# Routing by logits a step earlier, slots gathered with swapped operands, rows transposed earlier for the experts, mixture weights split inside the mixture

## The diff under test

In routing, TensorE takes unit t-1's logits before unit t's transposes. Each step of the search gets seven more products whose result nobody reads. GpSimd makes the split parts of the probabilities and widened constants. The one-hots lie with the expert innermost, the gathering has its two operands swapped (40 columns stationary, 128 moving), and its result is transposed back at the end. In the expert phase the next tile's transposes move from the third quarter of a tile to the first. The mixture's separate weight block goes; its weights come three transfers per expert through a ring of four buffers, ScalarE makes the high parts and GpSimd the low ones during the first tile.

```diff
-        def unit(t, nxt, there):
+        def unit(t, nxt, there, early):
             u = t % 2
+            logits = [("L", 1 - u)] if there else []
             s = [("LN1", (t + 1) % NX)] if nxt else []
-            return s + [("LN2", u, t % NX), ("T", u)] + ([("L", 1 - u)] if there else [])
-
-        pre, first = [("LN1", 0)], [s for t in range(NX) for s in unit(t, True, t > 0)]
-        body = [s for t in range(NX) for s in unit(t, True, True)]
-        turns, last = NU // NX - 2, [s for t in range(NX) for s in unit(t, t < NX - 1, True)] + [("L", 1)]
+
+            return s + (logits if early else []) + [("LN2", u, t % NX), ("T", u)] + ([] if early else logits)
+
+        def program(early):
+            pre, first = [("LN1", 0)], [s for t in range(NX) for s in unit(t, True, t > 0, early)]
+            body = [s for t in range(NX) for s in unit(t, True, True, early)]
+            last = [s for t in range(NX) for s in unit(t, t < NX - 1, True, early)] + [("L", 1)]
+            return pre, first, body, NU // NX - 2, last, []
...
-                run_units(pe, emit, kinds, pre, first, body, turns, last, [])
+                run_units(pe, emit, kinds, *program(True))
...
-        hi = sb("hi", [P, E, NB], BF16)
+        hi = sb("hi", [P, NB, E], BF16)
         lo_f = sb("lo_f", [P, E, NB])
-        lo1 = sb("lo1", [P, E, NB], BF16)
+        lo1 = sb("lo1", [P, NB, E], BF16)
+
+        iota1_e = sb("iota1_e", [P, P, E], BF16)
+        iotahi_e = sb("iotahi_e", [P, HI, E], BF16)
+        seqno_e = sb("seqno_e", [P, NB, E], BF16)
         pparts = [sb(f"pparts{n}", [P, NB, E], BF16) for n in range(3)]
         prest = [sb(f"prest{n}", [P, NB, E]) for n in range(2)]
-        hot_hi = sb("hot_hi", [P, NB, E, HI], BF16)
-        rhs = sb("rhs", [P, NB, E, PARTS, HI], BF16)
-        hot_lo = [sb(f"hot_lo{u}", [P, E, P], BF16) for u in range(2)]
+        hot_hi = sb("hot_hi", [P, NB, HI, E], BF16)
+        rhs = sb("rhs", [P, NB, PARTS, HI, E], BF16)
+        hot_lo = [sb(f"hot_lo{u}", [P, P, E], BF16) for u in range(2)]
+        slots = sb("slots", [W, E * P])
...
+            @block.gpsimd
+            def _(pool):
+                nc.gpsimd.tensor_copy(iota1_e[:, :, :], iota1[:, :].unsqueeze(2).to_broadcast([P, P, E])).then_inc(s_wide, 1)
+                nc.gpsimd.tensor_copy(iotahi_e[:, :, :], iotahi[:, :].unsqueeze(2).to_broadcast([P, HI, E])).then_inc(s_wide, 1)
+                nc.gpsimd.tensor_copy(seqno_e[:, :, :], seqno[:, :].unsqueeze(2).to_broadcast([P, NB, E])).then_inc(s_wide, 1)
+
+                pool.wait_ge(s_prob, 1)
+                left, n_part = prob, 0
+                for n in range(3):
+                    nc.gpsimd.tensor_copy(pparts[n][:, :, :], left[:, :, :]).then_inc(s_parts, 1)
+                    n_part += 1
+                    if n < 2:
+                        pool.wait_ge(s_parts, n_part)
+                        nc.gpsimd.tensor_tensor(prest[n][:, :, :], left[:, :, :], pparts[n][:, :, :], ALU.subtract).then_inc(s_parts, 1)
+                        n_part += 1
+                        pool.wait_ge(s_parts, n_part)
+                        left = prest[n]
...
+                act.wait_ge(s_used, NB)
+                nc.scalar.activation(slots[:, 0:512], lps[0][0:W, :], ACT.Copy).then_inc(s_kept, 1)
...
                     nc.tensor.matmul(kps[:, 0:1], alike[:, :], cnt[:, :], start=True, stop=True).then_inc(s_tot, 1)
+
+                    for _ in range(7):
+                        nc.tensor.matmul(tps[1][:, 0:P], ident, ident, start=True, stop=True)
...
-                        mm = nc.tensor.matmul(lps[0][:, W * e:W * e + W], hot_lo[u][:, e, :],
-                                              rhs[:, bass.ds(b, 1), e, :, :].rearrange("p a n h -> p (a n h)"),
-                                              start=(first and e == 0), stop=last, skip_group_check=True)
+                        mm = nc.tensor.matmul(lps[e // 4][0:W, P * (e % 4):P * (e % 4) + P],
+                                              rhs[:, bass.ds(b, 1), :, :, e].rearrange("p a n h -> p (a n h)"), hot_lo[u][:, :, e],
+                                              start=(first and e % 4 == 0), stop=last, skip_group_check=True)
...
+                pe.wait_ge(s_kept, 2)
+                for e in range(E):
+                    mm = nc.tensor.transpose(tps[0][:, W * e:W * e + W], slots[:, P * e:P * e + P], ident[0:W, 0:W])
+                mm.then_inc(s_disp, 1)
...
+                over = lambda t: t.unsqueeze(2).to_broadcast([P, NB, HI, E])
+                dve.wait_ge(s_wide, 3)
+                seq(nc.vector.tensor_tensor(hot_hi[:, :, :, :], iotahi_e[:, :, :].unsqueeze(1).to_broadcast([P, NB, HI, E]), over(hi[:, :, :]), ALU.is_equal))
+                hot = hot_hi[:, :, :, :]
+                nc.vector.tensor_scalar(rhs[:, :, 0, :, :], hot, pcol[:, 0:1], None, ALU.mult)
+                nc.vector.tensor_tensor(rhs[:, :, 1, :, :], hot, over(seqno_e[:, :, :]), ALU.mult)
+                dve.wait_ge(s_parts, 5)
                 for n in range(3):
-                    seq(nc.vector.tensor_copy(pparts[n][:, :, :], left[:, :, :]))
-                    if n < 2:
-                        seq(nc.vector.tensor_tensor(prest[n][:, :, :], left[:, :, :], pparts[n][:, :, :], ALU.subtract))
-                        left = prest[n]
-                wide = lambda t: t[:, :, :].unsqueeze(3).to_broadcast([P, NB, E, HI]).rearrange("p b e h -> p (b e) h")
-                seq(nc.vector.tensor_tensor(hot_hi[:, :, :, :], iotahi[:, :].unsqueeze(1).unsqueeze(1).to_broadcast([P, NB, E, HI]),
-                                            hi[:, :, :].rearrange("p e b -> p b e").unsqueeze(3).to_broadcast([P, NB, E, HI]), ALU.is_equal))
-                hot = hot_hi[:, :, :, :]
-                nc.vector.tensor_scalar(rhs[:, :, :, 0, :], hot, pcol[:, 0:1], None, ALU.mult)
-                nc.vector.tensor_tensor(rhs[:, :, :, 1, :], hot, seqno[:, :].unsqueeze(2).unsqueeze(2).to_broadcast([P, NB, E, HI]), ALU.mult)
-                for n in range(3):
-                    ins = nc.vector.tensor_tensor(rhs[:, :, :, 2 + n, :], hot, pparts[n][:, :, :].unsqueeze(3).to_broadcast([P, NB, E, HI]), ALU.mult)
+                    ins = nc.vector.tensor_tensor(rhs[:, :, 2 + n, :, :], hot, over(pparts[n][:, :, :]), ALU.mult)
                 seq(ins)
...
-                    nc.vector.tensor_tensor(hot_lo[u][:, :, :], iota1[:, :].unsqueeze(1).to_broadcast([P, E, P]),
-                                            lo1[:, :, bass.ds(b, 1)].to_broadcast([P, E, P]), ALU.is_equal).then_inc(s_hot, 1)
+                    nc.vector.tensor_tensor(hot_lo[u][:, :, :], iota1_e[:, :, :], lo1[:, bass.ds(b, 1), :].to_broadcast([P, P, E]),
+                                            ALU.is_equal).then_inc(s_hot, 1)
...
-                seq(nc.vector.tensor_copy(found[:, :, :, :].rearrange("p e n h -> p (e n h)"), lps[0][:, 0:E * W]))
+                nc.vector.tensor_copy(slots[:, 512:1024], lps[1][0:W, :]).then_inc(s_kept, 1)
+                dve.wait_ge(s_disp, 1)
+                seq(nc.vector.tensor_copy(found[:, :, :, :].rearrange("p e n h -> p (e n h)"), tps[0][:, 0:E * W]))
...
-                if k == TC - 2 and nxt_tile:
+
+                if k == 0 and nxt_tile:
                     s.append(("GT", (nt // 2) % 2, nt % 2))
...
-def load_moe_weights(nc, a, lows, highs):
...
-    load_split(nc, "moe_weights", parts, [])
...
-def moe_phase(nc, x_in, x_out, ident, gate_in, lows, highs, n_exp):
+def moe_phase(nc, x_in, x_out, ident, gate_in, weights, n_exp):
...
+        RING = 4
+        raw = [sb(f"w_raw{n}", [P, 3, D]) for n in range(RING)]
...
+                if not prev and e + 2 < X:
+                    s.append(("SPW", e + 2))
...
+        pre[4:4] = [("SPW", 1)]
+        pre[2:2] = [("SPW", 0)]
...
+                        wait(sp, s_wl, 3 * (e - RING + 1))
+                        for (full, _, _), src in zip(expert_weights(e), expert_sources(e)):
+                            sp.dma_start(full, src).then_inc(s_raw[e % RING], 16)
...
+                        for n, (full, high, low) in enumerate(expert_weights(e)):
+                            pool.wait_ge(s_wh, 3 * e + n + 1)
+                            nc.gpsimd.tensor_tensor(low.bitcast(F32R), full, high, ALU.subtract).then_inc(s_wl, 1)
...
+                        if "GU" not in wk.n or wk.n["GU"] < X:
+
+                            pe.wait_ge(s_wl, 3 * e + 3)
...
+                        act.wait_ge(s_raw[e % RING], 48 * (e // RING + 1))
+                        for full, high, _ in expert_weights(e):
+                            nc.scalar.activation(high.bitcast(F32R), full, ACT.Copy).then_inc(s_wh, 1)
...
-            load_moe_weights(nc, a, lows, highs)
-            moe_phase(nc, x5, a["out"], ident[:, :], a["L1_ffn_gate_w"], lows, highs, E1)
+        moe_phase(nc, x5, a["out"], ident[:, :], a["L1_ffn_gate_w"],
+                  [(a[f"L1_ffn_w_{n}"], a[f"L1_ffn_sw_{n}"]) for n in ("gate", "up", "down")], E1)
```

(56 more changed lines are left out.)

## What the kernel has to compute

```python
x = x + _L0_attn_ref(_layernorm(x), ...)
x = x + _L0_xattn_ref(_layernorm(x), ctx, ctx, mask, ...)
x = x + _L0_ffn_ref(_layernorm(x), ...)
x = x + _L1_attn_ref(_layernorm(x), ...)
x = x + _L1_xattn_ref(ctx, ctx, _layernorm(x), mask, ...)
x = x + _L1_ffn_ref(_layernorm(x), ...)

def _L0_ffn_ref(x, Ws, bs, W1, b1, W2, b2):
    k = int(CAPACITY_FACTOR * N / E)                 # 8192 / 8 = 1024
    route_prob = softmax(xf @ Ws + bs, axis=-1).T
    route_vals, routes = jax.lax.top_k(route_prob, k)
    xin = xf[routes]
    h = gelu(einsum('ekd,edf->ekf', xin, W1) + b1[:, None, :])
    out = (einsum('ekf,efd->ekd', h, W2) + b2[:, None, :]) * route_vals[..., None]
    final = zeros((N, D)).at[routes.reshape(-1)].add(out.reshape(-1, D))

def _L1_ffn_ref(x, gate_w, w_gate, w_up, w_down, sw_gate, sw_up, sw_down):
    scores = sigmoid(l2norm(xf) @ l2norm(gate_w).T)
    topk_scores, topk_idx = jax.lax.top_k(scores, 8)
    combine = ...                                    # kept scores over their sum
    y = einsum('neh,ehd->ned', silu(xf @ w_gate) * (xf @ w_up), w_down)
    return einsum('ned,ne->nd', y, combine) + silu(xf @ sw_gate) * (xf @ sw_up) @ sw_down
```

## Where the time went without the edit

| | |
|---|---|
| time, median of 3 runs | 4792.45 us (4790.08 to 4792.87) |
| the profiled execution | 4789.17 us, span 4787.5 us |
| TensorE (PE) busy | 4268.2 us, 89% |
| VectorE (DVE) busy | 3217.4 us, 67% |
| ScalarE (ACT) busy | 2168.5 us, 45% |
| GpSimd (POOL) busy | 1521.9 us, 32% |

### Profiler output for the unedited kernel

The page is one execution under the profiler, slowest core; times in us unless marked ns, Lnnn a source line. Parts: engine busy times, 40 slices in busy tenths (PEclk is TensorE's granted clock), DMA queues, the critical chain, the costliest instruction groups (busy, mean ns, idle before and its releaser), DMA issues. The chain is left out here.

```text
span 4787.5 us, 113351 instructions
## 1 busy us (share of the span) xinstructions
PE 4268.2 (89%) x39304; PEld 3763.5 (79%) x39304; DVE 3217.4 (67%) x11544; ACT 2168.5 (45%) x5400; POOL 1521.9 (32%) x1492
## 2 busy tenths in 40 slices
PE   5999999999799997527899787999959999999999
PEld 4999999999688886525888676888848888888887
DVE  4555555555577775377777586999857777777776
ACT  2656656556577774101222243888713323323232
POOL 2222222222455554102555354888730000000000
PEclk9999999999999998556999898999979999999999
DMA  2000000000122122201332211222220000000000
GB/s 74 25 23 20 23 23 20 25 21 16 58 64 65 59 59 78 96 0 56 80 89 56 56 67 60 75 79 79 68 71 18 10 19 10 19 10 19 10 14 10
DMA packets 185563, 206.11 MB, mean 43 GB/s; under 512 B 17648, under 2 KB 171648, under 8 KB 185216
## 3 DMA queue, kind: packets, MB, share of 16 engines
q1 hardware_dynamic: 165856, 160.84, 11.1%
q0 software_dynamic: 19456, 41.96, 3.5%
HBM read 144.01 MB, written 58.72 MB: 42 GB/s over the span
## 5 line engine op out<-in xcount | busy, mean ns | idle before, releaser
L407 POOL TENSOR_TENSOR xattn_prob<-xattn_prob,xattn_nmax 128x512 f32<-128x512 f32 x512 | 529.6, 1051 | 314.4 <-DVE xattn_nmax L587 314.4
L587 DVE CUSTOM_DVE_ANT_0 xattn_prob<-xattn_s,xattn_maskadd 128x128 f32<-128x128 f32 x2048 | 453.3, 283 | 21.4 <-PE xattn_s L464 10.2
L874 ACT ACTIVATE attn_prob<-attn_prob,attn_nmax 128x128 f32<-128x128 f32 x1024 | 397.1, 397 | 17.8 <-DVE attn_nmax L914 17.8
L2254 ACT ACTIVATE moe_hT<-moe_h 128x512 fp32r<-128x512 f32 x272 | 172.0, 632 | 502.9 <-DVE moe_h L2341 502.9
L2356 DVE SCALAR_TENSOR_TENSOR moe_acc<-moe_d,moe_comb,moe_acc 128x256 f32<-128x256 f32 x960 | 396.7, 475 | 0.0
L548 ACT ACTIVATE xattn_probT<-xattn_t 128x512 f32<-128x512 f32 x512 | 306.4, 598 | 188.0 <-PE xattn_t L472 183.1
L772 POOL TENSOR_TENSOR attn_prob<-attn_prob,attn_rinv 128x512 f32<-128x512 f32 x256 | 260.0, 1042 | 402.2 <-DVE attn_rinv L920 402.2
L2219 PE MATMUL moe_d<-wdown_high,moe_hT 128*128 128x256 f32 x1088 | 311.9, 287 | 33.6 <-DVE moe_acc L2356 33.2
L538 ACT ACTIVATE xattn_prob<-xattn_prob 128x512 f32<-128x512 f32 x512 | 322.3, 630 | 26.1 <-POOL xattn_prob L407 26.1
L472 PE MATMUL xattn_t<-ident,xattn_prob 128*128 128x128 f32 x2048 | 324.6, 281 | 4.9 <-ACT xattn_probT L548 4.5
L2343 DVE TENSOR_TENSOR moe_hT_lo<-moe_h,moe_hT 128x512 fp32r<-128x512 f32 x272 | 188.3, 692 | 190.0 <-ACT moe_hT L2254 190.0
(11 more groups left out here) (351 smaller groups left out, 13429.8 us busy)
## 6 DMA issues: line engine op xcount, KB each, us to landing
xattn_cs<-ctx SPq DMA_DIRECT2D x64, 256.0 KB, 3.1
x_after_xattn<-xattn_xout SPq DMA_DIRECT2D x128, 128.0 KB, 2.1
expert_w_full<-L_ffn_W SPq DMA_DIRECT2D x16, 1024.0 KB, 6.6
attn_xs<-x SPq DMA_DIRECT2D x32, 256.0 KB, 2.7
attn_xres<-x SPq DMA_DIRECT2D x64, 128.0 KB, 2.1
x_after_attn<-attn_xout SPq DMA_DIRECT2D x64, 128.0 KB, 1.7
xattn_xs<-x_after_attn SPq DMA_DIRECT2D x32, 256.0 KB, 3.1
xattn_maskraw<-mask_Bx1xSxS_ik SPq DMA_DIRECT2D x64, 128.0 KB, 2.5
```

Of the source, the lines that this page charges most:

```text
L407: nc.gpsimd.tensor_tensor(prob[g][:, hs, :], prob[g][:, hs, :], nmax[g][:, hs].unsqueeze(2).to_broadcast([P, 4, P]), ALU.subtract).then_in ...
L587: nc.vector.tensor_tensor_reduce(out=prob[g][:, head, :], in0=s_ps[g % 2][head // 4][:, P * (head % 4):P * (head % 4) + P], in1=maskadd[u] ...
L874: nc.scalar.activation(prob[g][:, head, :], prob[g][:, head, :], ACT.Exp, scale=-1.0, bias=nmax[g][:, head:head + 1], accum_out=rsum[g][:, ...
```

## On the chip

Faster: a run takes 1.7% less time than it did.

The changed kernel takes 4712.03 us (median of 4 runs, 4706.16 to 4718.99) against 4792.66 us: a ratio of 0.9833, 95% interval 0.9816 to 0.985. That is 80.6 us or 1.7% faster, where 149 us were forecast, and above the range of 4595 to 4690 us. At a margin of 2% it counts as the same time, to which the prediction gave a chance of 0.01. The profiled execution is the slowest of the four, 4718.99 us with a span of 4717.2 us, so the trace shows 70.3 us of the gain.

The account below looks back on a forecast made before the run. Three touched stages were taken as bound by chains with TensorE waiting or idle, so savings reach the end. 44 + 11 + 30 + 3 - 2 + 23 + 40 = 149 us gave 4643 us, 8 in 10 between 4595 and 4690.

Parts of the forecast that it names:

- The step that failed: Gathering into the slots: each of 64 blocks falls from 1.31 to perhaps 0.85 us, held by TensorE's wider products.
- that term: One-hots of the gathering's 64 blocks: contiguous 16-bit operands let VectorE take two elements per cycle, saving 30 us.
- Logits ahead of the transposes: 16 routing units: logits move beside VectorE's norms, a unit falls from 9.2 to 6.3 us, 44 us saved.
- Spare products in the search: Search steps in routing: a few slow steps while the clock is low, then slightly quicker ones, counted as zero.
- Ranks and one-hots: Before the gathering: five one-hot operations of 4.43 us save 11 us, probability parts leaving VectorE save 3 us.
- Experts: Expert phase: the 33.3 us wait for split rows goes, part returns as waits on VectorE's queue, 23 us saved.
- part of it returns: Expert phase: part of the removed 33.3 us comes back as later waits on VectorE's queue, leaving 23 us.
- Mixture: Mixture's start: 50.0 us of standstill around the weight block shrink to about 10, saving 40 us.
- The rival outcome: Whole kernel slower, some 4915 us: search, gathering blocks and first mixture tile cost more; chance of slower 0.02.
- The other two parts: Low clock costs the search 1.5 us in each of 30 steps (45); first mixture tile stalls on weights (60).

## Looking back

### Why the prediction was wrong

The main cause of the missing 69 us is the gathering into the slots. It was forecast 28 us shorter and came out 37.0 us longer (82.4 to 119.4 us), 65 us of difference. About 36 us of that is the cost of a layout: TensorE reads a moving operand whose neighbouring columns lie 16 bytes apart, at 0.229 us per product of 128 columns. The other 29 us did not come in any run: none brought the gathering more than 1.5 us below the 82.4 us it took before the change.

- **The step that failed.** The forecast had the gathering's block of eight products fall from 1.31 us to about 0.85, "held by TensorE's wider products". Over eight products that is 0.106 us each, the price of 128 columns at one a clock at the lower level of 1.2 GHz (0.107 us) and of nothing else. VectorE's half of the claim was right: laying the experts innermost took its one-hot from 1.22 to 0.69 us. But the layout that gives VectorE neighbouring elements scatters TensorE's columns over steps of 16 bytes, and the swap made the scattered operand the wide moving one, so a block took 1.83 us. With the step halved to 8 bytes and all else kept, the spacing of the products was 0.135 us, the gathering about 36 us shorter and the kernel at 4673.06 us in place of 4712.03. With the moving operand packed the kernel took 4686.6 us in one run, and TensorE's busy time in the gathering fell by 43 us. With only the operands put back the kernel took 4667.28 us, with the gathering 38.5 us shorter. With only the stationary operand packed the products stayed at 0.227 us. The Trainium skill, "Advanced Engine Details and Errata", section "SBUF Cachelines", says that the memory works in lines of 16 bytes and wants two accesses to a line for full speed; these runs agree, since 8 bytes were cheap and 16 were not. The page gives no size for the penalty.
- **The rest of that term.** Even without the scattering, the 30 us would not have come. At 8 bytes two blocks take 2.60 us against 2.62 before the change: 2.34 us of products and 0.26 at the turn of the loop. Columns are not what those 2.34 us are made of. In the loop products came 0.13 us apart with 40 columns moving as with 128, packed or 8 bytes apart, while ahead of the loop the first eight took 0.45 us before the change, with 40 columns, and 1.08 us with 128 packed ones, 0.11 us apart. The trace of the kernel before had this price: its sixteen products of two blocks took 2.22 us, so this loop would keep TensorE at about 1.24 us a block however fast VectorE's one-hot got (an estimate: half of those 2.22 us and of the 0.26 at the turn). With the operands put back and the one-hot at 0.69 us, the gathering took 80.9 us against 82.4. What sets the 0.13 us was not tried.
- **The clock.** During the gathering it is 0.50 in all of these kernels. With 80 spare products ahead it stood at 1.0 as the gathering began and fell within two microseconds, and the gathering kept its 117 us; the seven or so products at the upper level were 0.23 us apart as well. So a cold start is not the cause. The spare products ended 2.16 us before the gathering began, and whether that gap or the products let the clock fall was not tried; that 117 us of busy time did not raise it again is shown.
- **Logits ahead of the transposes.** Forecast 44 us, measured 43.0. The mechanism was right: TensorE's own series of 1.95 us of transposes, 0.69 of waiting for ScalarE's copy and 3.58 of logits set the unit's time, 6.1 us.
- **Spare products in the search.** Forecast zero, measured 0.8 us shorter: two slow steps while the clock rises, then 1.79 in place of 1.89 us a step.
- **Ranks and one-hots.** Forecast 14 us, measured 10.9. VectorE's five wide operations that build the other one-hot and its products fell from 4.4 to 2.3 us each as argued, and GpSimd took over the splitting of the probabilities; missed were VectorE's two writes into the turned layout, 2.6 us more (0.43 to 1.31 and 0.69 to 2.42 us).
- **Experts.** Forecast 23 us, measured 19.0. TensorE's 33.3 us of waiting for split rows went; 11.8 us more for split weights and 10.9 us for split hidden rows came, as the forecast's "part of it returns" had it. That leaves about 11 us. The other 8 us were not in the forecast: TensorE's busy time in this stage fell from 393.6 to 385.6 us, with the granted clock at 0.96 in place of 0.93. That the sum came near is partly luck.
- **Mixture.** Forecast 40 us, measured 38.4: 43.1 us of standing still went with the separate weight block, and 4.7 came back in the mixture, which is within what it varies by (1259 to 1277 us).

The rival outcome, a slower kernel, had the direction of one part right: it had the gathering's wider products double each block, from 1.31 to 2.62 us, 84 us in all. A block took 1.83 us and the gathering 37.0 us more, and for another reason, the step of 16 bytes and not the width; nor did the one-hots keep their pace, as it had it. The other two parts did not occur, and the 43 us in the units and 38 in the mixture carried the result.

### What to carry to other kernels

A layout has two readers. When a change packs an operand for VectorE, the step in bytes that TensorE will then see, column by column, belongs in the sum, above all for the operand with many columns; halving that step by splitting the innermost dimension in two groups kept VectorE's faster one-hot here and gave 39 us. When a stage's bound engine gets faster, the next price to look up is that of the engine that waited, product by product with the loop's turn, in rows of the same loop: here TensorE's 1.11 us a block, without the turn, stood behind VectorE's 1.18, so that a one-hot 0.53 us faster brought 1.5 us in 64 blocks. Priced by columns, that engine looked faster than its own trace showed it.

### What the runs showed of the hardware that was not expected

- Products of 128 moving columns in bf16 with 40 stationary columns, at the lower clock of 1.2 GHz: the first eight, ahead of the loop, took 1.08 us with packed columns, 1.14 us with 8 bytes from column to column and 2.04 us with 16. With 16 bytes they were 0.229 us apart throughout, and the first products at the upper clock were 0.23 us apart too.
- In the gathering's loop products came 0.13 us apart with 40 moving columns as with 128, packed or 8 bytes apart, though ahead of the loop those with 40 packed columns had taken 0.45 us for eight.
- With both operands 16 bytes apart, 128 columns stationary and 40 moving, the first eight took 0.85 us in place of 0.45; in the loop sixteen took 2.27 us in place of 2.22. Which of the two operands costs this is not shown.
- VectorE's writes: 4096 elements of bf16 written 80 bytes apart took 17.7 us, against 2.3 us in the packed layout, and a scalar product 9.0 against 1.3 us.
- With spare products ahead, TensorE's granted clock fell from 1.0 to 0.50 within two microseconds of the gathering's first product, which came after 2.16 us of standing idle, and stayed there for 115 us in which TensorE was busy all the time.
